# Two edge layers: the last 24 one-hot rows on four row tiles, and each supertile's sums over both column halves

### Which function is being tuned?

```python
# layer 1 (second): 8 edge types, then a GRU cell
A = edge_emb[edge_type].reshape(-1, 16, 16)
msg = einsum('emh,eh->em', A, features[src])
m = segment_sum(msg, dst)          # then the GRU cell on m and features
# layer 3 (fourth): 90 edge types
e = concatenate([h[src] @ Ws.T, he @ Ws.T, h[dst] @ Ws.T]) @ Wa.T
msg = einsum('ei,eio->eo', h[src], W_rel[rel_type]) * e
h_out = segment_sum(msg, dst)
```

### Which lines change?

- The last 24 rows stand four times in the partitions, at 0, 32, 64 and 96: high and low part for each half of the edges. In layer 1 the four matmuls that use them are issued one behind the other, each on its own 32 rows of the array and into its own PSUM bank. In layer 3, which has two banks for this, they are issued in twos. Their one-hot block is built for 512 columns on 128 partitions instead of 1,024 on 24, and its keys are loaded by eight small DMAs instead of two.
- Even edge blocks of a supertile add up in one column half of the array, odd ones in the other. Both halves are copied and stored (two DMAs instead of one), side by side in rows that are twice as wide, and `gru_step` and `finish` load these wider rows and add twice as many parts.
- In layer 3 the sums alternate between two banks, of which one is shared with the fold matmuls. In layer 1 the table sums use one bank, so each waits for the copy of the last.
- Ten supertiles of layer 1 and seven of layer 3 go from table to matmul.

```diff
-LEAD1, DIRECT1, ROWS_AHEAD = 3, 90, 12
-PLAIN, LEAD, DIRECT = 11, 2, 104
+LEAD1, DIRECT1, ROWS_AHEAD = 3, 80, 12
+PLAIN, LEAD, DIRECT = 11, 2, 97
 BEYOND = 1 << 20
 
...
-    m1_dram = nc.dram_tensor("m1_rows", (2, MROWS, F), F32).ap()
-    m3_dram = nc.dram_tensor("m3_rows", (2, MROWS, 2 * F), F32).ap()
+    m1_dram = nc.dram_tensor("m1_rows", (2, MROWS, 2 * F), F32).ap()
+    m3_dram = nc.dram_tensor("m3_rows", (2, MROWS, 4 * F), F32).ap()
 
     v_dram = {c: nc.dram_tensor(f"v_rows{c}", (NP, c), F32).ap() for c in (F, 64)}
...
         gates = sb(gru, tag + "gates", [P, NT, 4 * F])
         d = dict(Y=sb(gru, tag + "gru_Y", [2 * F + 2, NP]), ps=banks(gru, tag + "gru_ps", 8), free={})
-        m = [sb(gru, f"{tag}gru_m{i}", [P, NT, F]) for i in range(2)]
-        for i in range(2):
-            m_tok = s_load.by(sp.dma_start(m[i][:, :, :], m1_dram[i, 0:NP, :].rearrange("(t p) f -> p t f", p=P)), 16)
+        spare = gates[:, :, :].rearrange("p t c -> p (t c)").rearrange("p (i t c) -> p i t c", i=2, c=2 * F)
+        m = [spare[:, i, :, 0:x.shape[1]] for i, x in enumerate(sums)]
+        for i, x in enumerate(sums):
+            m_tok = s_load.by(sp.dma_start(m[i], x[0:NP, :].rearrange("(t p) f -> p t f", p=P)), 16)
         step(dve, dve.memset(Z[:, :, 2 * F:2 * F + 2], 1.0))
         step(dve, dve.tensor_copy(Z[:, :, F:2 * F], H[:, :, :]))
         need(dve, m_tok)
-        z_tok = link(dve, dve.tensor_tensor(Z[:, :, 0:F], m[0][:, :, :], m[1][:, :, :], ALU.add))
...
+    def add_blocks(to, parts, c):
+
+        total = parts[0]
+        for x in parts[1:]:
+            link(dve, dve.tensor_tensor(total, total, x, ALU.add))
+        if total.shape[2] == c:
+            return link(dve, dve.tensor_copy(to, total))
+        return link(dve, dve.tensor_tensor(to, total[:, :, 0:c], total[:, :, c:2 * c], ALU.add))
+
+    def finish(tag, l3, sums):
+
+        M = [sb(l3, f"{tag}M{i}", [P, NT, x.shape[1]])[:, :, :] for i, x in enumerate(sums)]
+        both = sb(l3, f"{tag}M_both", [P, NT, 2 * F])
+        for i, x in enumerate(sums):
+            m_tok = s_load.by(sp.dma_start(M[i], x[0:NP, :].rearrange("(t p) f -> p t f", p=P)), 16)
 
         link(dve, dve.tensor_tensor(q1[:, :, :], H[:, :, :], under(t_u[:, 2 * F:3 * F], NT), ALU.mult))
         link(dve, dve.tensor_reduce(mean[:, :], q1[:, :, :], AX.X, ALU.add))
         need(dve, m_tok)
-        link(dve, dve.tensor_tensor(M[0][:, :, :], M[0][:, :, :], M[1][:, :, :], ALU.add))
-        link(dve, dve.tensor_tensor(q1[:, :, :], M[0][:, :, 0:F], over(mean[:, :], F), ALU.mult))
-        link(dve, dve.tensor_tensor(q1[:, :, :], q1[:, :, :], M[0][:, :, F:2 * F], ALU.add))
+        add_blocks(both[:, :, :], M, 2 * F)
+        link(dve, dve.tensor_tensor(q1[:, :, :], both[:, :, 0:F], over(mean[:, :], F), ALU.mult))
+        link(dve, dve.tensor_tensor(q1[:, :, :], q1[:, :, :], both[:, :, F:2 * F], ALU.add))
         x_tok = link(dve, dve.tensor_tensor(X[:, :, :], X[:, :, :], q1[:, :, :], ALU.add))
         need(sp, x_tok)
...
             wide = wide if wide is not None else sb(s, f"h_wide{s_load.n}", [P, GJ, KK * F])
-            parts = [sb(s, f"h_part{s_load.n}_{p}", [P, GJ, KK * F], F16) for p in range(2)]
+            parts = [sb(s, f"h_part{s_load.n}_{p}", [P, GJ - 1, KK * F], F16) for p in range(2)]
+            last = sb(s, f"h_last{s_load.n}", [P, KK * F], F16)
             fold = sb(s, f"fold{s_load.n}", [P, F], F16)
             step(dve, dve.tensor_copy(fold[:, :], w("fold8")))
             full = KK * P * (GJ - 1)
             s_wide, s_far = Counted(nc, f"wide_in{s_load.n}"), Counted(nc, f"far_in{s_load.n}")
...
             dve.wait_ge(*tok)
-            toks = []
-            for rows, js in ((P, slice(0, GJ - 1)), (LASTK, slice(GJ - 1, GJ))):
-                hi, lo, src = parts[0][0:rows, js, :], parts[1][0:rows, js, :], wide[0:rows, js, :]
-                link(dve, dve.tensor_scalar(hi, src, HSCALE - 1.0, None, ALU.mult))
-                toks.append(step(dve, dve.scalar_tensor_tensor(lo, src, HSCALE, hi, ALU.mult, ALU.subtract)))
-            return parts, fold, [toks[-1], far_tok]
+            hi, lo, src = parts[0][:, :, :], parts[1][:, :, :], wide[:, 0:GJ - 1, :]
+            link(dve, dve.tensor_scalar(hi, src, HSCALE - 1.0, None, ALU.mult))
+            step(dve, dve.scalar_tensor_tensor(lo, src, HSCALE, hi, ALU.mult, ALU.subtract))
+            for g in range(4):
+                to, src = last[QR * g:QR * g + LASTK, :], wide[QR * g:QR * g + LASTK, GJ - 1, :]
+                tok = step(dve, dve.tensor_scalar(to, src, HSCALE - 1.0, None, ALU.mult))
+                if g % 2:
+                    dve.wait_ge(*tok)
+                    tok = step(dve, dve.scalar_tensor_tensor(to, src, HSCALE, to, ALU.mult, ALU.subtract))
+            return parts, last, fold, [tok, far_tok]
+
+        def load_last_keys(arrived, to, k):
+            for g in range(4):
+                e = slice(k * SE + g // 2 * HE, k * SE + (g // 2 + 1) * HE)
+                arrived.by(sp.dma_start(to[QR * g:QR * g + LASTK, :], key2_dram[:, e].to_broadcast([LASTK, HE])), 16)
+                tok = arrived.by(sp.dma_start(to[QR * g + LASTK:QR * (g + 1), :], key1_dram[:, e].to_broadcast([QR - LASTK, HE])), 16)
+            return tok
 
...
-            def gather(i, h):
+                hot_tok[i] = c_hot.by(dve.tensor_scalar(hot[b][:, GJ - 1, 0:HE], klast[b][:, :], w("at_key")[:, GJ - 1:GJ], None, ALU.is_equal))
+
+            def gather(i):
                 b = i % 2
                 pe.wait_ge(*hot_tok[i])
                 if i:
-                    pe.wait_ge(*selt[i - 1, h])
-                for p in range(2):
-                    for j in range(GJ):
-                        m = P if j < GJ - 1 else ROWS6
-                        ins = pe.matmul(ps_g[2 * h + p][:, 0:HE], parts[p][0:m, j, :], hot[b][0:m, j, h * HE:(h + 1) * HE],
-                                        start=j == 0, stop=j == GJ - 1)
-                    gat[i, h] = c_gat.by(ins)
-                    act.wait_ge(*gat[i, h])
-                    if i >= 2 and p == 0:
-                        act.wait_ge(*fold_tok[i - 2])
-                    selt[i, h] = c_sel.by(act.activation(sel[b][2 * h + p][:, :], ps_g[2 * h + p][:, 0:HE], ACT.Relu))
+                    pe.wait_ge(*selt[i - 1, HALVES - 1])
+                for g in range(2 * HALVES):
+                    at = slice(QR * g, QR * g + ROWS6)
+                    pe.matmul(ps_g[g][:, 0:HE], last[at, :], hot[b][at, GJ - 1, 0:HE], start=True, stop=False, tile_position=(QR * g, 0))
+                for h in range(HALVES):
+                    for p in range(2):
+                        for j in range(GJ - 1):
+                            ins = pe.matmul(ps_g[2 * h + p][:, 0:HE], parts[p][:, j, :], hot[b][:, j, h * HE:(h + 1) * HE], start=False, stop=j == GJ - 2)
+                        gat[i, h] = c_gat.by(ins)
+                        act.wait_ge(*gat[i, h])
+                        if i >= 2 and h == 0 and p == 0:
+                            act.wait_ge(*fold_tok[i - 2])
+                        selt[i, h] = c_sel.by(act.activation(sel[b][2 * h + p][:, :], ps_g[2 * h + p][:, 0:HE], ACT.Relu))
 
             def fold_rows(i):
...
-                at = slice(g % 2 * WIN, (g % 2 + 1) * WIN)
                 pe.wait_ge(*dst_tok[g])
                 pe.wait_ge(*r_tok_[g])
-                if g >= 2:
-                    pe.wait_ge(*sum_tok[GK[g - 2]])
+                if g:
+                    pe.wait_ge(*sum_tok[GK[g - 1]])
                 for j in range(SUP):
-                    ins = pe.matmul(ps_a[at, 0:F], dstw[g % 3][:, j, :], rows[g % RG][:, j, :], start=j == 0, stop=j == SUP - 1, tile_position=(0, g % 2 * WIN))
+                    z = j % 2 * WIN
+                    ins = pe.matmul(ps_a[z:z + WIN, 0:F], dstw[g % 3][:, j, :], rows[g % RG][:, j, :], start=j < 2, stop=j >= SUP - 2, tile_position=(0, z))
                 a_tok[g] = c_a.by(ins)
 
-            def put_sums(k, ready, bank, turn):
+            def put_sums(k, ready, turn=0):
                 h, at = k % 2, slice(turn % 2 * WIN, (turn % 2 + 1) * WIN)
                 base = act.value_load(baseI[0:1, k:k + 1], min_val=0, max_val=MROWS - WIN)
                 act.wait_ge(*ready)
                 if o_out[h].n:
                     act.wait_ge(o_out[h].sem, o_out[h].n)
-                sum_tok[k] = c_sums.by(act.activation(sums[h][at, :], bank[at, 0:F], ACT.Copy))
-                act.wait_ge(*sum_tok[k])
-                o_out[h].by(act.dma_start(m1_dram[h, bass.ds(base, WIN), :], sums[h][at, :]), 16)
+                if kinds[k] == "matmul":
+                    sum_tok[k] = c_sums.by(act.activation(whole[h][at, 0:F], ps_m[at, 0:F], ACT.Copy))
+                    act.wait_ge(*sum_tok[k])
+                    o_out[h].by(act.dma_start(m1_dram[h, bass.ds(base, WIN), :], whole[h][at, :]), 16)
+                else:
```

(135 more changed lines are left out.)

### What did one profiled run look like?

The page is one execution under the profiler, slowest core; times in us unless marked ns, Lnnn a source line. Parts: engine busy times, 40 slices in busy tenths (PEclk is TensorE's granted clock), DMA queues, the critical chain, the costliest instruction groups (busy, mean ns, idle before and its releaser), DMA issues. The chain is left out here.

```text
span 4424.2 us, 76827 instructions
## 1 busy us (share of the span) xinstructions
PE 3799.4 (86%) x27371; PEld 2039.8 (46%) x27371; DVE 2829.6 (64%) x6898; ACT 1210.5 (27%) x2648; POOL 2076.3 (47%) x1925
## 2 busy tenths in 40 slices
PE   3777777779999997999999999746899999999995
PEld 1344444435445554444444444333456555555553
DVE  8999999732222212677766666532599887777875
ACT  1555555300110000233333333212522222222221
POOL 0000000266000000677777777701577777777775
PEclk7999999879989997899999999856799998889897
DMA  4222212377425346322222121147822222222222
GB/s 150 55 55 56 55 55 55 114 303 273 165 91 204 134 172 269 79 42 44 42 39 40 39 39 39 25 115 298 302 66 49 50 45 45 45 44 41 49 44 30
DMA packets 344683, 426.56 MB, mean 96 GB/s; under 512 B 247187, under 2 KB 281501, under 8 KB 333033
## 3 DMA queue, kind: packets, MB, share of 16 engines
q1 hardware_dynamic: 233184, 376.11, 24.8%
q0 software_dynamic: 56960, 28.03, 5.3%
q10 hardware_dynamic: 54154, 17.42, 1.8%
HBM read 328.75 MB, written 92.58 MB: 95 GB/s over the span
## 5 line engine op out<-in xcount | busy, mean ns | idle before, releaser
L1401 POOL DMA_INDIRECT rows<-typed_table,ring x720 | 862.1, 1197 | 249.4 <-issue 218.5
L1118 PE MATMUL L_ps<-ring,L_T 128*128 128x448 fp8e4 (+1 forms) x4802 | 696.1, 401 | 68.1 <-DMA ring<-adj 44.4
L482 PE MATMUL cells<-keys,lows 128*128 128x392 f16 x2352 | 535.7, 348 | 194.1 <-DVE keys L464 193.8
L1749 PE MATMUL l_ps_g<-ring,h_part 128*128 128x512 f16 (+1 forms) x2436 | 620.8, 389 | 0.0
L464 DVE TENSOR_SCALAR keys<-iotaC,recs 128x392 f16<-128x392 f16 x2352 | 572.5, 322 | 1.2
L1719 POOL DMA_INDIRECT ring<-typed_table,l_idxA x432 | 480.8, 1113 | 160.8 <-issue 130.1
L1118 PEld LDWEIGHTS L_ps<-ring,L_T 128*128 128x128 f16 (+1 forms) x4802 | 339.7, 108 | 412.7 <-issue 78.8
L1719 POOL DMA_INDIRECT l_rows<-typed_table,l_idxA x400 | 443.7, 1109 | 121.9 <-issue 121.0
L532 ACT ACTIVATE ring<-cells 128x392 fp8e4<-128x392 f32 x784 | 390.1, 498 | 377.0 <-PE cells L482 375.6
L482 PEld LDWEIGHTS cells<-keys,lows 128*128 128x128 f16 x2352 | 278.7, 148 | 446.7 <-DVE keys L464 420.6
L1125 DVE SCALAR_TENSOR_TENSOR L_Y<-L_ps,L_scale,dinvB 128x448 f32<-128x448 f32 x98 | 66.9, 684 | 607.1 <-PE L_ps L1118 607.1
(11 more groups left out here) (254 smaller groups left out, 4467.3 us busy)
## 6 DMA issues: line engine op xcount, KB each, us to landing
ring<-adj SPq DMA_DIRECT2D x71, 2744.0 KB, 10.5
adj<-ring SPq DMA_DIRECT2D x14, 2744.0 KB, 8.6
typed_table<-ring SPq DMA_DIRECT2D x49, 765.0 KB, 5.0
krow<-src_div_row SPq DMA_DIRECT2D x112, 256.0 KB
l_krow<-src_div_row SPq DMA_DIRECT2D x87, 256.0 KB
l_trow<-type_row SPq DMA_DIRECT2D x98, 180.0 KB
attr<-in_he POOLq DMA_DIRECT2D x25, 512.0 KB, 7.1
recs<-edge_records SPq DMA_DIRECT2D x784, 3.0 KB, 1.6
```

Source lines behind the costliest of these rows:

```text
L482: ins = pe.matmul(cells[g % CB][:, 0:COLS], lows[g // QG % 3][:, :, g % QG * KT + j], keys[g % OB][:, j, :], start=j == 0, stop=j == KT - 1)
L1118: ins = pe.matmul(bank[at:at + rows, 0:CH], d["T"][:, k, 0:rows], ring[r][:, k, :], start=n < side, stop=n >= NT - side, tile_position=(0, ...
L1401: r_tok_[g] = r_in[b].by(pool.indirect_dma_start(rows[b][:, j, :], None, t1_dram, bass.IndirectOffsetOnAxis(ap=idxA[:, k * SUP + j:k * SUP ...
L1749: ins = pe.matmul(ps_g[p][:, 0:HE], parts[p][0:m, j, :], hot[b][0:m, j, h * HE:(h + 1) * HE], start=j == 0, stop=j == GJ - 1)
```

### How long did it take before?

| | us |
|---|---|
| median of 3 runs (lowest to highest) | 4424.95 (4423.44 to 4429.24) |
| the profiled execution: its time, its span | 4427.88, 4424.2 |
| busy of the span: TensorE, VectorE, ScalarE, GpSimd | 3799.4, 2829.6, 1210.5, 2076.3 |

### What was predicted before the run?

GpSimd's indirect DMAs were taken to bound both edge layers, with TensorE close behind. From 4425 us, less 100 for layer 1 and 65 for layer 3, plus 20 for wider sums, came 4280 us, range 4235 to 4345.

### Did it help?

Faster: a run takes 0.68% less time than it did.

| | before | after |
|---|---|---|
| time, median (lowest to highest), us | 4423.93 (4421.73 to 4429.24) | 4395.23 (4385.05 to 4400.25) |
| ratio, 95% interval | | 0.9932 (0.9921 to 0.9942) |
| span of the profiled execution, us | 4424.2 | 4391.0 |
| busy: TensorE, VectorE, GpSimd, us | 3799.4, 2829.6, 2076.3 | 3675.7, 2927.5, 1841.7 |

The kernel is 0.7% faster, 29 us and not the 145 that were forecast. The DMAs of the trace after, against the earlier trace rows: count, min/median/max in ns, first and last start.

A forecast was written before the change was run, and what follows sets the result against it.

The forecast's parts named there:

- layer 1 -100 us: Layer 1: 80 fewer indirect DMAs (120 us), TensorE level with GpSimd at 960 us; taken as 100 us saved.
- layer 3 -65 us: Layer 3: 56 fewer indirect DMAs (77 us), some waits coming back; taken as 65 us saved.
- wider loads +20 us: End of both layers: loading the wider sums may take twice as long and adds grow; about 20 us lost together.
- near 3290: Layer 3: start of TensorE's 94 matmul supertiles, which at 10.7 us each take 1005 us.
- slower case: Edge layers: neither row tiles nor column halves overlap, TensorE needs 1060 and 1109 us; about 4445 us, slower given 0.05.
- savings on TensorE: Per supertile: row tiles save 0.64 us in layer 1, 0.43 in layer 3; overlapping halves perhaps 0.4 per sum.
- The forecast that the time follows GpSimd: Both edge layers: GpSimd's indirect DMAs run almost without a wait, and each layer ends just behind the last.
- 11.8 us at full clock: Layer 3 before the change: TensorE's time per matmul supertile when fully busy, 17 in 200 us.

### Why was the prediction wrong?

The forecast was 4280 us (4235 to 4345), the sum of three terms: layer 1 -100 us, layer 3 -65 us, wider loads +20 us. Measured were 4395.23 us against 4423.93 before. The kernel got faster, as forecast, but by 29 us and not 145, and what kept the time above the range is a wait that the forecast did not have.

**The main cause.** In layer 3 the sums now alternate between two PSUM banks, one of which the fold matmuls use too. In 55 of the iterations the last sums are on that bank, and the fold waits for ScalarE's copy of them, which stands behind two stores in ScalarE's queue: 57 waits, 119.5 us, 2.1 us each. With the table sums always on the other bank, one line of code, the kernel took 4184.93 us, 210 us less, and the waits were 1.3 us in all. With all of them on the shared bank it took 4559.61 us (one execution). With the banks alternating and only the stores moved behind the copies it took 4197.37 us. So this is shown, and by two independent edits.

**What it cost beyond the wait.** The changed kernel and the one with fixed banks differ by 210 us in span (4391.0 against 4181.0) and by 118 us in fold waits. In stretches with the wait the granted clock of TensorE was 0.83 to 0.86, a mix of the two levels of 1.2 and 2.4 GHz; without it, 0.95 to 1.00. An iteration with the wait took 12.4 us at full clock and 14.3 on average (seven in 100 us), without it 10.2. The Trainium skill, "TensorE: Matmul & The Clock Gate", section "What's actually happening", has it that the array is at half rate by default and that activity releases it; the traces agree, since the clock fell only where TensorE idled. The 92 us that remain are about what the clock costs: an estimate from these rows is 57 x (14.3 - 12.4) = 108 us. GpSimd's new waits for a free buffer (88.2 us) are not a part of it, since TensorE's waits other than for the copies were 7 us in that layer.

**The step that failed** is the term of layer 3: the forecast added up a gain of 77 us from 56 DMAs fewer and took "65 for layer 3, since some waits come back". The change itself says that the bank is shared and that a sum has two stores; the forecast gave this no price. The trace of the kernel before could have bounded it: one store took 0.49 us of ScalarE's queue, and in the changed kernel's order (sums, copy, stores, sums, copy, stores, fold) two stores and a copy stand between the last sums and the fold. Layer 3 took 58 us more from first to last gather matmul (1206.0 against 1147.8) instead of 65 less.

**Without the wait the same term was too small, by more than the range allows.** The kernel with fixed banks, 4184.93 us, is 50 us below the forecast's lower end. There GpSimd's DMAs of layer 3 took 1015 us from first to last, 162 less than before. Of this 79 us are the 56 DMAs fewer (1.41 us each before), and the rest is that the others came closer together, 1.31 us apart; in the forecast they stayed at 1.38. With the shift of supertiles alone they were 1.44 apart, so it is the rest of the change that brings them closer; by which of its parts was not looked into. The wait thus hid an error of the other sign.

**Two start times were misread.** The forecast let TensorE begin its matmul supertiles of layer 3 "near 3290" and had the table complete at about 3245. In the trace before the first gather matmul is at 3220.3, and the first DMA that had waited for the table at 3212.6. So its slower case, that neither row tiles nor column halves overlap, was priced too high at 4445 us: the shift of supertiles alone, which has neither, took 4353.46 us.

**Layer 1, forecast -100 us: right.** Its last store comes 107 us earlier (2774.2 against 2880.7). There GpSimd still sets the pace (640 DMAs, 1.52 us apart), and its sums do not share a bank with the fold.

**The savings on TensorE were larger than forecast.** Row tiles do overlap. The gather of a layer 1 supertile at full clock, first before, then after (the row of 4 is the four row tiles):

```profile
1999.80 6.93 PE L1421 MATMUL ps_g<-dinvB,h_part 128*128 128x512 f16 x28
2006.66 0.64 PE L1466 MATMUL ps_x<-dsth,dinvB 128*128 128x64 f16 x16
...
2005.28 0.40 PE L1449 MATMUL ps_g<-hot,h_last 24*128 24x512 f16 x4
2005.61 5.35 PE L1453 MATMUL ps_g<-hot,h_part 128*128 128x512 f16 x24
2010.80 0.63 PE L1497 MATMUL ps_x<-dsth,dinvB 128*128 128x64 f16 x16
```

It takes 5.5 us (2005.28 to 2010.80) where it took 6.9 (1999.80 to 2006.66). That is 1.3 us and not 0.64, since a 24-row matmul among 128-row ones had cost not 0.21 but about 0.4 us: (6.86 - 24 x 0.216) / 4. In layer 3 the gather went from 6.87 to 6.13 us, so the pairs save 0.7 us and not 0.43. Splitting the sums brings 1.08 us down to about 0.65, as forecast. A layer 1 supertile took 300 / 42.2 = 7.1 us against 7.9 forecast (1013 of the 128-row gather matmuls, 24 to a supertile, in 300 us at full clock), and one of layer 3 without the wait 10.2 us against 10.7.

**The forecast that the time follows GpSimd was half of it.** With the shift alone the kernel took 4353.46 us; I had expected 4400 to 4450. In its trace layer 3's DMAs begin 20 us earlier and take 56 us less. In the kernel before, TensorE waited in layer 3 for rows and for VectorE, which itself waited 214 us for rows, and its clock was 0.93; with fewer rows to wait for it ran at 1.00 throughout. The price "11.8 us at full clock" was right (11.6 measured), but I had not set it against the 13.2 us that a supertile took on average before, 1147.8 / 87.

**The wider loads, forecast +20 us: about +14.** From the load's issue to the end layer 3 takes 34 us (before 26), and the GRU step gets its sums 6 us later. Another 11 us, not forecast, went into the part of layer 3 in which the table is made (128.3 us from the first expansion to the first gather matmul, 117.3 before); its cause was not looked into.

The Trainium skill, "TensorEngine Tiling (Array Packing)", section "PSUM Bottleneck", warns that tiling speeds up TensorE but not the evacuation of PSUM, which may then become the bound. Here the trace shows a variant: ScalarE was 24% busy in layer 3 (287 of 1206 us), and what held TensorE was the order of its queue.

### What carries over to other kernels?

When two uses share a PSUM bank, write down for one iteration what stands in the reader engine's in-order queue between the last write and the next use, DMA issues included: here 2.1 us a turn, in 57 turns, and the clock lost with them turned a gain of 5% into one of 0.7%. A mean hides it where an assignment alternates; cut the stage into windows, and compare the best with the worst. When TensorE waits now and then, set its price at full clock against the average period as well (here 11.6 and 13.2 us): removing the waits gives the clock back too.

### What did the runs show of the hardware?

- A matmul on 24 rows between matmuls on 128 rows cost about 0.4 us of TensorE, where one of 128 rows with as many columns took 0.216; four on row tiles in a row together cost about 0.33 (2005.28 to the next at 2005.61).
- Issuing a DMA from ScalarE took 0.49 us for 64 partitions and 1.02 us for 128, so one large store saved almost nothing over two small ones (1.14 us), and the kernel with it took 4430.95 us against 4395.23.
- With TensorE busy almost without a gap (1050 of 1052 us, and 1095 of 1095) the granted clock was 1.00; with 2.1 us of idling in nearly each iteration of 14.6 us it was 0.84 on average over 1369 us.
- GpSimd's indirect DMAs of layer 3 were 1.41 us apart before, 1.44 with the shift alone and 1.31 with the whole change and fixed banks; why was not looked into.
